# Attention with value products of 32 columns in four column groups, and denominators summed by the Pool engine

## The edit

A value product now has 32 columns, and the four key tiles of a group go to four column groups of PSUM, at 0, 32, 64 and 96. The key's count is no longer a factor of `vv`: its logarithm is the bias of the exponential, which makes one instruction of each tile. The Pool engine adds up the probability tiles of an iteration into `total`; `fold_heads` then multiplies `total` with a column of ones for the denominators. `prob` has three buffers for two.

```diff
-        vv = sb("vv", [P, 2, KT, VW], F32)
-        prob = sb("prob", [P, 2, 4, CH], F32)
+        vv = sb("vv", [P, 2, KT, HD], F32)
+        prob = sb("prob", [P, SETS, 4, CH], F32)
+        often = sb("often", [P, KT], F32)
+        total = sb("total", [P, 2, 2, CH], F32)
...
         def _(pool):
...
+            for n in range(NIT):
+                for i in range(GROUPS):
+                    if n or i:
+                        pool.wait_ge(summed, n * GROUPS + i)
+                    if i < KG:
+                        pool.wait_ge(prob_ok, n * HALVES + 2 * i + 2)
+                        p = prob[:, (n * GROUPS + i) % SETS]
+                        if i == 0:
+                            if n >= 2:
+                                pool.wait_ge(folded, n - 1)
+                            pool.tensor_tensor(total[:, n % 2], p[:, 0:2], p[:, 2:4], ALU.add).then_inc(summed, 1)
+                        else:
+                            pool.tensor_tensor(total[:, n % 2], total[:, n % 2], p[:, 0:2], ALU.add).then_inc(own_p, 1)
+                            pool.wait_ge(own_p, n * (KG - 1) + i)
+                            pool.tensor_tensor(total[:, n % 2], total[:, n % 2], p[:, 2:4], ALU.add).then_inc(summed, 1)
+                    else:
+                        pool.wait_ge(prob_ok, (n + 1) * HALVES)
+                        pool.tensor_tensor(total[0:KEND, n % 2, 0], total[0:KEND, n % 2, 0],
+                                           prob[0:KEND, (n * GROUPS + i) % SETS, 0], ALU.add).then_inc(summed, 1)
...
             def exps(n, i, h):
                 act.wait_ge(score, n * HALVES + 2 * i + h + 1)
-                done = n * HALVES + 2 * (i - 2) + h + 1 if i >= 2 else (n * HALVES - 2 + h if i == 0 else n * HALVES)
-                if done > 0:
-                    act.wait_ge(pv, done)
+                g = n * GROUPS + i - SETS
+                if g >= 0 and h == 0:
+                    act.wait_ge(pv, g + 1)
+                    act.wait_ge(summed, g + 1)
+                at = prob[:, (n * GROUPS + i) % SETS]
                 if i < KG:
-                    at = slice(2 * h, 2 * h + 2)
-                    act.activation(prob[:, (n + i) % 2, at, :], ps_s[:, at, 0:CH], ACT.Exp).then_inc(prob_ok, 1)
+                    act.activation(at[:, 2 * h], ps_s[:, 2 * h, 0:CH], ACT.Exp, bias=often[:, 2 * h * KG + i:2 * h * KG + i + 1])
+                    act.activation(at[:, 2 * h + 1], ps_s[:, 2 * h + 1, 0:CH], ACT.Exp,
+                                   bias=often[:, (2 * h + 1) * KG + i:(2 * h + 1) * KG + i + 1]).then_inc(prob_ok, 1)
...
             def fold_heads(n):
                 pe.wait_ge(osb_ok, n + 1)
+                pe.wait_ge(summed, (n + 1) * GROUPS)
                 for q in range(TPC):
-                    ins = pe.matmul(ps_m[0:QT, q * VW:(q + 1) * VW], osb[:, q * QT:(q + 1) * QT], fold[:],
-                                    start=True, stop=True)
+                    pe.matmul(ps_m[0:QT, q * VW:q * VW + HD], osb[:, q * QT:(q + 1) * QT], fold[:], start=True, stop=True)
+                sums = [total[:, n % 2, 0], total[:, n % 2, 1]]
+                for q in range(TPC):
+                    for x, t in enumerate(sums):
+                        ins = pe.matmul(ps_m[0:QT, q * VW + HD:(q + 1) * VW], t[:, q * QT:(q + 1) * QT], ones[:, 0:1],
+                                        start=(x == 0), stop=(x == len(sums) - 1))
                 ins.then_inc(folded, 1)
...
-            def values(n, i, h):
+            def values(n, i):
                 slot = n // NCH % 2
-                pe.wait_ge(prob_ok, n * HALVES + 2 * i + h + 1)
-                if n and i == 0 and h == 0:
+                pe.wait_ge(prob_ok, n * HALVES + min(2 * i + 2, HALVES))
+                if n and i == 0:
                     pe.wait_ge(osb_ok, n)
-                for half in range(2 if i < KG else 1):
-                    g = 2 * h + half
+                at = prob[:, (n * GROUPS + i) % SETS]
+                for g in range(4 if i < KG else 1):
                     kt = g * KG + i if i < KG else KT - 1
                     r = P if i < KG else KEND
-                    o = 64 * half
-                    ins = pe.matmul(ps_o[o:o + VW, 0:CH], vv[0:r, slot, kt], prob[0:r, (n + i) % 2, g, :],
-                                    start=(i == 0 and h == 0), stop=(i == KG) if half == 0 else (i == KG - 1 and h == 1),
-                                    skip_group_check=True)
+                    ins = pe.matmul(ps_o[g * HD:(g + 1) * HD, 0:CH], vv[0:r, slot, kt], at[0:r, g],
+                                    start=(i == 0), stop=(i == KG) if g == 0 else (i == KG - 1), skip_group_check=True)
                 ins.then_inc(pv, 1)
...
                     if i == 0 and n:
-                        values(n - 1, KG, 0)
+                        values(n - 1, KG)
                     leading(n + 2, js[:2])
                     if i:
-                        values(n, i - 1, 0)
+                        values(n, i - 1)
...
                     leading(n + 2, js[2:])
-                    if i:
-                        values(n, i - 1, 1)
                     if i + 1 < GROUPS:
                         scores(n, i + 1)
```

More of the change, by code:

```diff
@@ L95, in build @@
             "full": [dram(f"{x}_full", [B * C, NTOK], F32) for x in "qk"],
-            "v": dram("v_rows", [B * HEADS, P, KT * VW], F32),
+            "v": dram("v_rows", [B * HEADS, P, KT * HD], F32),
             "swap": dram("rare_by_target", [QT, P, BCAP], F32),
@@ L141, in prepare @@
         bvb = sb("bvb", [P, C], F32)
-        wk = sb("wk", [P, KT], F32)
         identf = sb("identf0", [P, P], F32)
@@ L146, in prepare @@
         vtmp = sb("vtmp", [P, 2, C], F32)
-        vrow = sb("vrow", [P, HEADS, KT, VW], F32)
+        vrow = sb("vrow", [P, HEADS, KT, HD], F32)
         raw = sb("raw", [P, 2, 2, PC], I32)
@@ L204, in _ @@
             sp.dma_start(bvb[:], a["bv"].partition_broadcast(P)).then_inc(w_in, 16)
-            sp.dma_start(wk[:], a["mult"]).then_inc(w_in, 16)
             def load_piece(i):
@@ L293, in _ @@
                             if j == 0:
-                                act.wait_ge(w_in, 16 * 7)
+                                act.wait_ge(w_in, 16 * 6)
                             if j >= 2:
@@ L307, in _ @@
                         act.wait_ge(v_out, 16 * b)
-                    act.activation(vrow[:, :, kt, 0:HD], vtmp[:, n % 2].rearrange("p (h d) -> p h d", d=HD),
-                                   ACT.Copy, scale=wk[:, kt:kt + 1]).then_inc(v_ok, 1)
+                    act.activation(vrow[:, :, kt, :], vtmp[:, n % 2].rearrange("p (h d) -> p h d", d=HD),
+                                   ACT.Copy).then_inc(v_ok, 1)
         @block.tensor
@@ L326, in _ @@
                     t += 1
-                pe.wait_ge(w_in, 16 * 7)
+                pe.wait_ge(w_in, 16 * 6)
                 for i in range(2):
@@ L353, in _ @@
             own_t.inc(dve.memset(e["col"][:, NPIECE * NSEG * CAP:HCOLS], 0.0))
-            dve.wait_ge(w_in, 16 * 7)
+            dve.wait_ge(w_in, 16 * 6)
             dve.wait_ge(const, 3)
@@ L360, in value_sums @@
                     n = vsub[0]
[L361 to L367, removed]
                     dve.wait_ge(v_ps, n + 1)
@@ L465, in attend @@
         LT = (4, 3)
+        SETS = 3
         qa = sb("qa", [P, 2, NTOK], BF16)
@@ L479, in attend @@
         lower = sb("lower", [P, 1], F32)
-        fold = sb("fold", [P, VW], F32)
+        fold = sb("fold", [P, HD], F32)
         identf = sb("identf", [P, P], F32)
@@ L532, in attend @@
         work = sem("work")
+        own_p = sem("own1_pool")
         over_ok = sem("over_ok")
@@ L536, in attend @@
         gamma_in = sem("gamma_in")
+        often_in = sem("often_in")
+        summed = sem("summed")
         COUNT, FOLD, ROWS = 0, 2, 4
@@ L576, in load @@
                 get(vv[:, slot].rearrange("p t w -> p (t w)"), s["v"][hd])
+            sp.dma_start(often[:], a["mult"]).then_inc(often_in, 16)
             load(0)
@@ L580, in _ @@
             for hd in range(2, B * HEADS):
-                sp.wait_ge(pv, (hd - 1) * NCH * HALVES)
+                sp.wait_ge(pv, (hd - 1) * NCH * GROUPS)
                 load(hd)
@@ L602, in _ @@
                                pattern=[[-1, P]], channel_multiplier=1).then_inc(const, 1)
[L604 to L608, removed]
+            for g in range(4):
+                if g == 0:
+                    pool.wait_ge(const, 1)
+                pool.wait_ge(zeroed, 2 + g)
+                ins = pool.affine_select(out=fold[:], in_=fold[:], compare_op=ALU.not_equal, fill=1.0, base=-g * HD,
+                                         pattern=[[-1, HD]], channel_multiplier=1)
+                if g < 3:
+                    ins.then_inc(zeroed, 1)
+            ins.then_inc(const, 1)
             pool.iota(lanes[:], [[1, QT]], base=0, channel_multiplier=0,
@@ L629, in exps @@
                 act.wait_ge(score, n * HALVES + 2 * i + h + 1)
```

(26 more changed lines are left out.)

## What the kernel has to compute

```python
p = WINDOW // 2                                   # 3
xp = jnp.pad(x, ((0, 0), (p, p), (p, p), (0, 0)), mode='reflect')
q = _to_heads(_conv1x1(x, Wq, bq), N_HEADS)       # 2 images, 8 heads of 32, 56*56 queries
k = _to_heads(_conv1x1(xp, Wk, bk), N_HEADS)
v = _to_heads(_conv1x1(xp, Wv, bv), N_HEADS)
energy = jnp.einsum('bhdq,bhdk->bhqk', q, k)
attn = jax.nn.softmax(energy, axis=-1)
out = jnp.einsum('bhdk,bhqk->bhdq', v, attn)
...
return gamma * out + x
...
t = t + _L1_attn_ref(_ln_t(t), ...)               # layer 1: attention across the two images, then
t = t + _L1_ffn_ref(_ln_t(t), ...)                # a graph-gated mixture of experts
```

## The kernel as it stood

| What | Number |
|---|---|
| Median of 3 runs | 5472.98 us |
| Profiled execution, its span | 5470.99 us, 5469.2 us |
| Mean granted TensorE clock | 0.908 |
| Busy, whole span: PE, DVE, ACT, POOL | 4556.1, 3358.3, 1764.8, 547.4 us |
| Busy, 2000 to 2250 us (250 us): PE, DVE, ACT, POOL | 240.59, 165.21, 99.49, 0.00 us |
| Granted clock, 2000 to 2250 us | 0.99 |

### One profiled run, no edit

One profiled execution on the slowest core, in us unless ns is written; L12 is line 12 of the kernel. 1 busy time (PEld: TensorE's weight loads), 2 busy tenths in 40 slices (PEclk: granted clock), 3 DMA queues, 4 the chain that ended last, 5 costly groups with the idle time before them and its releaser, 6 DMA issues. The chain is left out here.

```text
span 5469.2 us, 65836 instructions
## 1 busy us (share of the span) xinstructions
PE 4556.1 (83%) x24854; PEld 1853.7 (34%) x24854; DVE 3358.3 (61%) x7431; ACT 1764.8 (32%) x2395; POOL 547.4 (10%) x572
## 2 busy tenths in 40 slices
PE   3437999999989999999999999999666537877787
PEld 1322222333323223333333333333233315545555
DVE  7877767666677666666666666666455334444443
ACT  2322333444333334434443344434211212222222
POOL 5320000000000000000000000000010157631000
PEclk7777999999999999999999999999777558888888
DMA  5332011011010110110110110100000031100000
GB/s 152 109 105 48 1 30 30 8 30 30 1 30 1 30 30 1 31 30 1 31 30 1 31 28 3 30 1 1 9 0 0 0 53 16 14 11 9 7 6 8
DMA packets 109303, 135.04 MB, mean 25 GB/s; under 512 B 49976, under 2 KB 93448, under 8 KB 106984
## 3 DMA queue, kind: packets, MB, share of 16 engines
q1 hardware_dynamic: 98248, 127.78, 9.3%
q0 software_dynamic: 10784, 3.63, 1.1%
HBM read 90.83 MB, written 40.53 MB: 24 GB/s over the span
## 5 line engine op out<-in xcount | busy, mean ns | idle before, releaser
L914 DVE TENSOR_REDUCE part<-ps_a 128x1 f32<-128x448 f32 x2800 | 1626.0, 620 | 1081.0 <-PE ps_a L674 1074.5
L635 ACT ACTIVATE prob<-ps_s 128x896 f32<-128x896 f32 x1344 | 1171.0, 915 | 1781.1 <-PE ps_s L718 1781.1
L743 PE MATMUL ps_o<-prob,vv 128*33 128x448 f32 (+1 forms) x5600 | 1410.4, 559 | 0.0
L674 PE MATMUL ps_a<-ka,qa 128*128 128x448 bf16 x2800 | 865.6, 367 | 193.7 <-DVE part L914 159.0
L715 PE MATMUL ps_s<-qf,kf 32*128 32x448 f32 (+1 forms) x5600 | 821.5, 599 | 1.9 <-ACT prob L635 1.9
L1656 PE MATMUL ps_h<-xhT,we 128*128 x896 | 417.0, 624 | 272.6 <-ACT hid L1623 218.6
L674 PEld LDWEIGHTS ps_a<-ka,qa 128*128 128x128 bf16 x2800 | 216.6, 100 | 1089.8 <-DVE part L914 648.3
L715 PEld LDWEIGHTS ps_s<-qf,kf 32*128 32x128 f32 (+1 forms) x5600 | 235.6, 185 | 527.4 <-issue 417.2
L1693 DVE SCALAR_TENSOR_TENSOR xtok<-ps_y,gate,xtok 112x256 f32<-112x256 f32 x224 | 92.9, 477 | 508.6 <-PE ps_y L1665 508.6
L1665 PE MATMUL ps_y<-we,hid 128*112 128x256 f32 x1792 | 393.6, 379 | 0.0
L743 PEld LDWEIGHTS ps_o<-prob,vv 128*33 128x33 f32 (+1 forms) x5600 | 222.5, 110 | 461.3 <-issue 426.1
(11 more groups left out here) (229 smaller groups left out, 3265.7 us busy)
## 6 DMA issues: line engine op xcount, KB each, us to landing
qf<-q_full SPq DMA_DIRECT2D x64, 392.0 KB, 10.2
qa<-q_parts SPq DMA_DIRECT2D x64, 196.0 KB, 3.8
ka<-k_parts SPq DMA_DIRECT2D x64, 196.0 KB, 5.6
raw<-in_edge SPq DMA_DIRECT2D x8, 1024.0 KB, 5.6
v_rows<-vrow SPq DMA_DIRECT2D x2, 3300.0 KB, 10.0
vv<-v_rows SPq DMA_DIRECT2D x16, 412.5 KB, 11.8
xtok<-in_x SPq DMA_DIRECT2D x2, 3136.0 KB, 22.1
q_full<-full SPq DMA_DIRECT2D x28, 224.0 KB, 2.2
```

Of the source, the lines that this page charges most:

```text
L635: act.activation(prob[:, (n + i) % 2, at, :], ps_s[:, at, 0:CH], ACT.Exp).then_inc(prob_ok, 1)
L674: pe.matmul(ps_a[g % 2][0:w, 0:CH], qa[:, slot, q * P:q * P + w], ka[:, slot, kc * CH:(kc + 1) * CH], start=True, stop=True).then_inc(lead, 1)
L743: ins = pe.matmul(ps_o[o:o + VW, 0:CH], vv[0:r, slot, kt], prob[0:r, (n + i) % 2, g, :], start=(i == 0 and h == 0), stop=(i == KG) if half ...
L914: dve.tensor_reduce(part[0:w, m % 2, t, kc:kc + 1], ps_a[g % 2][0:w, 0:CH], AX.X, ALU.max)\
```

## A guess before measuring

TensorE sets the loop's pace at 30.0 us an iteration; about 2.2 saved leaves 27.8, raised to 29.0 for Pool and VectorE holding each other up. 112 times 1.0 saved is about 110 us: 5365 us, range 5200 to 5530.

## On the chip

Run time went up by 4.2%.

The kernel now takes 5700.34 us (5697.91 to 5711.52), against 5473.65 us before: 1.0418 times as long, 95% interval 1.04 to 1.0436. That is 227 us in 112 iterations, 2.0 us in each, on top of the 30.0 us of before.

A forecast was written before the change was run, and what follows sets the result against it.

The forecast's parts named there:

- The prediction's sum of TensorE's work: Attention loop on TensorE: net about 2.2 us saved from 30.0 us an iteration, near 27.8 us.
- Eight value products in four column groups: Value products on TensorE: overlapping, eight take about 0.9 us for 1.75; six groups save about 5.2 us an iteration.
- The one-column products for the denominators: Added on TensorE: eight products, each a full weight load in two passes; sixteen passes cost about 1.8 us.
- four exponentials: Per group: four take 2.2 us, leading products and values fill only about 2.0, so about 0.2 us shows.
- A Pool add: Pool engine: an add of 896 elements takes about 2.05 us; all adds together 23.6 us, 25 with gaps.
- starves the leading products: VectorE, delayed in turn, starves TensorE's leading products; together with Pool's need, 29.0 us an iteration was expected.
- the collision: Pool engine against VectorE: if the one-hots block Pool, it needs 28.5 us an iteration.
- the one-hots alone: VectorE operations that may block Pool: 2.37 us for the first, about half of that for the second.
- The prediction's own case for the slower side: Pool and VectorE block each other, leading products wait 3 us: 30.9 us an iteration, 5570 us; slower 0.31.

## Review

### Why the prediction was wrong

**The cause.** The kernel became 4.2% slower because the Pool engine's adds read SBUF all through the loop. With the adds cut to 8 columns it took 5205.7 us, so their width costs 495 us of 5700.3; the same adds put into the kernel before, where nobody waits for them, took it from 5471.3 to 6034.9 us; and with Pool operations that only write, 1.62 us each for an add's 2.08, it took 5207.0 us. A VectorE operation with two SBUF inputs waits for a Pool add in progress, and a Pool add waits for such an operation. On the mean the add into `xtok` grew from 0.29 to 1.91 us, the first one-hot from 2.37 to 2.97, the second from 1.26 to 2.11. VectorE then takes the maxima late, and TensorE, with two PSUM buffers for leading products, stands idle: 405.6 us in all with the adds, 63.4 us with narrow ones.

The Trainium skill, page "SBUF — State Buffer", section "Who interferes with whom", says that a VectorE instruction with two SBUF inputs contends with a GpSimd instruction that reads SBUF and not with one that only writes it. GpSimd is the Pool engine: by that rule the one-hots and the add into `xtok` are held up by adds and not by an iota, and the traces agree, with 1.91 us beside adds and 0.29 us beside the iota for the add into `xtok`. The same section of the Trainium skill says that a VectorE instruction in a two-port performance mode contends with GpSimd, and names `tensor_scalar` among those that can enter such a mode. The scaling that makes `gden`, a `tensor_scalar`, fits that, with 229 ns before the change and 1023 ns at the median beside the iota; in which mode it ran no trace shows.

**Where the 495 us lie.** Between the profiled runs with full and with narrow adds (5709.5 and 5208.3 us, 501 apart), TensorE's wait for maxima is 342 us longer (405.6 less 63.4). Four groups of its products take 152 us more, at a granted clock of 0.90 in the loop for 0.95: value products 806.2 for 769.0, leading products 933.6 for 880.9, scores 912.6 for 865.2, products with the maxima 317.6 for 303.2. The scores' waits for exponentials are 32 us shorter. That leaves 39 us in smaller groups. Over the loop as a whole TensorE is busy 178 us longer and idle 327 us longer.

**What was right.** The prediction's sum of TensorE's work, 2.2 us saved an iteration and 27.8 us left, came out nearly right: the kernel with narrow adds gained 266 us, 2.4 us an iteration. So did its terms. Eight value products in four column groups start 0.89 us before what follows, against about 1.75 us for the two pairs of before, and all value products took 769.0 us for 1410.4, 5.7 us less an iteration where 5.2 were forecast. The one-column products for the denominators take 1.71 us, forecast at 1.8; four exponentials run 2.2 us from first to last, as forecast, and the scores wait 143.0 us for them, 0.2 us for each of the 672 groups of four tiles. A Pool add took 2.08 us, forecast at 2.05. There was luck in the total, for two things that the sum left out nearly cancelled: with narrow adds TensorE waited 96 us less for maxima than before the change (63.4 for 159.0), and its other products took 72 us more at a loop clock of 0.95 for 0.98 (scores 865.2 for 821.5, leading products 880.9 for 865.6, products with the maxima 303.2 for 290.1).

**What failed.** The prediction said that VectorE, delayed in turn, starves the leading products, and went from 27.8 to 29.0 us an iteration for it. The mechanism was right and the size was not: 1.2 us forecast, 4.4 us measured (495 us over 112). Three things went into that. It reckoned the collision as time that the Pool engine loses, 28.5 us of need for an iteration; but the Pool engine was busy only 82% of the changed kernel's loop, holds included, one of its add lines alone waited 457 us for probabilities, and the time that counted was lost on VectorE. It counted the one-hots alone: the short add into `xtok` waits for most of an add each time, and moving one of its inputs to PSUM gave back 180 us. And it had no term for the clock, which lay at 0.95 in the loop with narrow adds and 0.90 with full ones. The prediction's own case for the slower side, three more microseconds of waiting and 5570 us, named this mechanism and was itself too small by 130 us.

**What stays open.** The add into `xtok` accounts for 180 us. With it put right, TensorE still waited 246.3 us for maxima, 183 us more than with narrow adds. The one-hots' growth is 163 us of VectorE's time (112 times 0.60 and 0.85 us); no run put them right alone, so how the other 315 us divide among the one-hots, the smaller edge operations and the clock is not shown. ScalarE waited 52.9 us for the Pool engine's sums in the changed kernel; how much of that reached TensorE is not shown either, but the adds put alone into the kernel before, where nobody waits for them, cost 564 us.

### What to carry to other kernels

Work moved to an idle Pool engine can be paid for by VectorE if it reads SBUF: count the VectorE operations with two SBUF inputs, charge each up to one Pool operation (here 0.60, 0.85 and 1.62 us of 2.08 on the mean), and ask what waits on VectorE behind them. Look also at what runs just ahead: an operation that is itself held up ends as a new Pool operation starts, and a two-input operation close behind it waits for nearly all of that one. A short operation can pay more than a long one, so it is worth putting one of its inputs in PSUM. Price the halves of such a change apart: here all of it but the width of the adds was a gain of about 5%.

### What the runs showed of the hardware

- The hold goes both ways: a Pool add of 2.08 us at the median lasted 5.47 us at most, and second one-hots of 1.26 us lasted up to 3.14 us.
- A held operation sets the time of the next hold: in 111 of 112 iterations a Pool add started within 0.1 us of the end of `gden`, and the add into `xtok`, 0.3 us behind, took 1.92 us at the median in place of 0.29.
- Reductions from PSUM are not held up: one maximum took 620 ns before and 618 ns beside the adds. Nor is the operation that makes `mrows` from one SBUF tile, a scalar of each row and PSUM, 671 ns in both.
- TensorE's clock fell to the lower of its two levels (0.50, 1.2 GHz) after stalls, and not only then. After the stall of 1.84 us, scores took 1.62 us at a granted clock of 0.58, which stood at 0.50 from 3026.8 to 3028.0 us; from 3029.3 us it was 1.00 (2.4 GHz), and scores took 1.03 us again. But at 2107.7 us of the same run the one-column products ran for 1.71 us at 1.00, TensorE stayed busy, and from 2111.5 to 2113.3 us the clock stood at 0.50. The granted clock lay at 0.98 in the loop before, 0.95 with narrow adds, 0.92 with the adds alone put in, 0.90 with the whole change; what the one-column products cost in clock was not tried apart.
- Four column groups of f32 products overlap: eight instructions take 0.96 us, where four in two groups took 0.95 us.
